# A mixture of experts in tiles of 256 slots, with W_up as the stationary operand and no turn of the hidden rows

### What does this kernel compute?

```python
xn = layernorm(x)                                   # x: 8 x 512 x 128, that is 4096 rows
# the attention part: uv = silu(xn' @ uv_w.T + uv_b), scores squared, out @ o_w.T + o_b
x_flat = xn.reshape(-1, 128)
probs = sigmoid(x_flat @ W_router)                  # 8 experts
topk_probs, topk_idx = top_k(probs, 2)
topk_probs = topk_probs / (topk_probs.sum(-1, keepdims=True) + 1e-6)
combine = zeros(N, 8).at[arange(N)[:, None], topk_idx].add(topk_probs)
out = square(relu(x_flat @ W_sh_up)) @ W_sh_down
for e in range(8):                                  # W_up: 8 x 128 x 512, W_down: 8 x 512 x 128
    h = square(relu(x_flat @ W_up[e]))
    out = out + combine[:, e:e + 1] * (h @ W_down[e])
result = x + attention(xn) + out
```

### What does the change do?

Each expert's slots are filled up to tiles of 256, and there are 39 such tiles. For each tile W_up of its expert (256 KB) is loaded and split, on ScalarE and VectorE, inside the loop; the splits in the attention turns are gone. The pieces of W_up are the stationary operand and the 256 turned rows move, so the product comes out with the hidden index on the partitions, and the four turns of the hidden rows are gone. ScalarE takes relu from PSUM straight into `hid_t` and squares one half, VectorE the other. The lags of the pipeline are 1, 2 and 3 tiles, and a step holds two row turns, twelve up matmuls and two down products of four pieces. GpSimd sends two results a step. Of the step functions only the new lines are shown.

```diff
-SLOT_TILES = TOPK * NT + NE
+PAIR = 2
+TILES = (TOPK * NT * P + NE * (PAIR * P - 1)) // (PAIR * P)
+SLOT_TILES = PAIR * TILES
...
-        wup_hi, wup_lo = sb("wup_hi", [P, NE, H], F32R), sb("wup_lo", [P, NE, H], F32R)
+        w_hi, w_lo = sb("w_hi", [P, 2, H], F32R), sb("w_lo", [P, 2, H], F32R)
+        region = sb("region", [P, (B - 2) * TOPK * T])
+        w_raw = region[:, 0:4 * H].rearrange("p (b h) -> p b h", b=4)
...
-        hid, hid_t = cut(9344, (2, H)), cut(10368, (2, H))
+        hid_t = cut(9344, (2, HC, PAIR * P))
...
+        P_SX, P_UP, P_Y = (banks[0], banks[7]), (banks[1:3], banks[3:5]), banks[5:7]
...
+        LAG_UP, LAG_DN, LAG_BACK = 1, 2, 3
+        STEPS = TILES + LAG_BACK
+        UNROLL = 4
+        IN_LOOP = TILES // UNROLL - 1
...
-            def load_up(r):
-                if r >= 2:
-                    sp.wait_ge(w_lo_made, r - 1)
-                sp.dma_start(stage[:, r % 2, :], w_up[r - 1]).then_inc(ld_w[r], 16)
...
-            load_up(1)
-            load_up(2)
             sp.wait_ge(zeros_set, 1)
             sp.dma_start(slots_in_v, zeros[:, :].unsqueeze(1).broadcast_to([P, SLOT_TILES, ROW_W])).then_inc(zero_filled, 16)
-            for r in range(3, ROUNDS):
-                load_up(r)
 
             sp.wait_ge(routed, 1)
             for e in range(0, NE, 2):
                 sp.dma_start(wdn[:, e:e + 2], w_down[e:e + 2].rearrange("e (c p) d -> p e c d", p=P)).then_inc(ld_wdn, 16)
 
 
+            ids = [sp.alloc_register(f"up_expert{k}") for k in range(UNROLL)]
...
+            def owners(first, n):
+                sp.load(ids[:n], owner[0:1, ds(first, n)])
+                return [sp.snap(r, min_val=0, max_val=NE - 1) for r in ids[:n]]
...
+            def load_up(j, e):
+                sp.dma_start(w_raw[:, j % 4, :], w_up[ds(e, 1)].rearrange("a p h -> p (a h)")).then_inc(ld_w[j % 4], 16)
...
+            def load_slots(j, at):
+                sp.dma_start(slot_x[:, j % 2], slots_in_v[:, at, :]).then_inc(ld_slots[j % 2], 16)
...
+            for j, e in enumerate(owners(0, UNROLL)):
+                load_up(j, e)
             for lane in range(IN_FLIGHT):
                 sp.wait_ge(tokens_sent[lane], 16 * TOPK * NT // IN_FLIGHT)
...
-                sp.dma_start(slot_x[:, h], slots_in_v[:, at, :]).then_inc(ld_slots[h], 16)
...
+            for j in range(2):
+                load_slots(j, slice(PAIR * j, PAIR * j + PAIR))
...
+            with sp.Fori(0, IN_LOOP) as i:
+                experts = owners(i * UNROLL + UNROLL, UNROLL)
+                for j in range(UNROLL):
+                    sp.wait_ge(sx_turned, i * UNROLL + (j + 1))
+                    sp.wait_ge(dest_made, i * (PAIR * UNROLL) + PAIR * (j + 1))
+                    load_slots(j, ds(i * (PAIR * UNROLL) + PAIR * (j + 2), PAIR))
+                    sp.wait_ge(w_lo_made, i * UNROLL + (j + 1))
+                    load_up(j, experts[j])
...
-                if 3 <= route < LAST:
-                    weights_hi(2 * route - 5)
-                    weights_hi(2 * route - 4)
...
             def step(s, j, _):
                 if s.exists():
                     act.wait_ge(sx_turned, s.plus(1))
                     if s.is_at_least(2):
...
+                        act.wait_ge(up_done, s.plus(-2, by=2))
+                    act.copy(sx_hi[:, j % 2, :], P_SX[j % 2][:, 0:PAIR * P]).then_inc(sx_hi_made, 1)
+                    act.wait_ge(ld_w[j % 4], s.back(j % 4).plus(16, by=4))
+                    act.copy(w_hi[:, j % 2, :], w_raw[:, j % 4, :]).then_inc(w_hi_made, 1)
                 n, h = s.back(LAG_UP), (j - LAG_UP) % 2
                 if n.exists():
...
                     if n.is_at_least(2):
...
+                        act.wait_ge(dn_done, n.plus(-2, by=2))
+                    for m in range(2):
+                        act.wait_ge(up_done, n.plus(m + 1, by=2))
+                        act.activation(hid_t[:, h, 2 * m:2 * m + 2, :].rearrange("p c s -> p (c s)"), P_UP[h][m][:, :], ACT.Relu)\
+                           .then_inc(relu_done, 1)
+                    act.wait_ge(relu_done, n.plus(1, by=2))
+                    kept = hid_t[:, h, 0:2, :].rearrange("p c s -> p (c s)")
+                    act.activation(kept, kept, ACT.Square).then_inc(hid_a_made, 1)
 
             expert_steps(act, step)
...
-                link(route_chain, dve.tensor_scalar(tiles_i[:, :], run[:, 15 + NT, :], float(P - 1), None, ALU.add))
-                link(route_chain, dve.tensor_scalar(tiles_n[:, :], tiles_i[:, :], 7, None, ALU.logical_shift_right))
+                link(route_chain, dve.tensor_scalar(tiles_i[:, :], run[:, 15 + NT, :], float(PAIR * P - 1), None, ALU.add))
+                link(route_chain, dve.tensor_scalar(tiles_n[:, :], tiles_i[:, :], 8, None, ALU.logical_shift_right))
...
-                if 3 <= route < LAST:
-                    weights_lo(2 * route - 5)
...
             def step(s, j, _):
                 if s.exists():
                     dve.wait_ge(sx_hi_made, s.plus(1))
...
+                    dve.tensor_tensor(sx_lo[:, j % 2, :], P_SX[j % 2][:, 0:PAIR * P], sx_hi[:, j % 2, :].bitcast(F32),
                                       ALU.subtract).then_inc(sx_lo_made, 1)
...
+                    dve.wait_ge(w_hi_made, s.plus(1))
+                    dve.tensor_tensor(w_lo[:, j % 2, :], w_raw[:, j % 4, :], w_hi[:, j % 2, :].bitcast(F32),
+                                      ALU.subtract).then_inc(w_lo_made, 1)
+                n, h = s.back(LAG_UP), (j - LAG_UP) % 2
                 if n.exists():
...
+                    dve.wait_ge(relu_done, n.plus(2, by=2))
+                    kept = hid_t[:, h, 2:4, :].rearrange("p c s -> p (c s)")
+                    dve.tensor_tensor(kept, kept, kept, ALU.mult).then_inc(hid_b_made, 1)
+                n = s.back(LAG_DN)
+                if n.exists():
+                    for half in range(PAIR):
+                        k = (j - LAG_DN) % 2 * PAIR + half
+                        dve.wait_ge(dn_done, n.plus(half + 1, by=PAIR))
+                        if n.is_at_least(2):
+                            dve.wait_ge(returned[k], n.back((j - LAG_DN) % 2).plus(0, by=8))
+                        w_at = (j - LAG_DN) % UNROLL * PAIR + half
+                        times = row_sum[:, w_at, 1:2]
+                        dve.tensor_scalar(slot_y[:, k, :], P_Y[half][:, 0:D], times, None, ALU.mult).then_inc(y_made, 1)
+                if s.exists():
+                    pair = slice(j % UNROLL * PAIR, (j % UNROLL + 1) * PAIR)
                     row_of = row_sum[:, pair, 0]
...
+                    if s.is_at_least(1):
+                        dve.wait_ge(dest_made, s.plus(0, by=PAIR))
+                    dve.tensor_tensor(row_sum[:, pair, :], slot_x[:, j % 2, :, 0:2], slot_x[:, j % 2, :, SENT_W:ROW_W], ALU.add)\
+                       .then_inc(row_summed, PAIR)
+                    dve.wait_ge(row_summed, s.plus(PAIR, by=PAIR))
+                    dve.scalar_tensor_tensor(spare_row[:, :], row_of, 0.0, cst[:, C_ROW:C_ROW + SLOT_TILES][:, ds(s.plus(0, by=PAIR), PAIR)],
+                                             ALU.is_equal, ALU.mult).then_inc(dest_parts, PAIR)
+                    dve.wait_ge(dest_parts, s.plus(PAIR, by=PAIR))
+                    dve.tensor_tensor(dest[:, pair], row_of, spare_row[:, :], ALU.add).then_inc(dest_made, PAIR)
             expert_steps(dve, step)
...
-            def step(s, j, experts):
...
+                first = s.back(LAG_DN)
+                there = [k for k in range(UNROLL) if first.back(-k).exists()]
+                regs = [id_regs[k] for k in there]
+                pe.load(regs, owner[0:1, ds(first.back(-there[0]).plus(0), len(regs))])
+                ids = dict(zip(there, [pe.snap(r, min_val=0, max_val=NE - 1) for r in regs]))
+                return [ids.get(k) for k in range(UNROLL)]
...
+            def step(s, j, dn_e):
                 if s.exists():
...
+                    pe.wait_ge(ld_slots[j % 2], s.back(j % 2).plus(16, by=8))
                     if s.is_at_least(2):
                         pe.wait_ge(sx_lo_made, s.plus(-1))
...
+                    for t in range(PAIR):
+                        last = pe.transpose(P_SX[j % 2][:, t * P:(t + 1) * P], slot_x[:, j % 2, t, X0:X0 + D], ident)
+                    last.then_inc(sx_turned, 1)
                 n, h = s.back(LAG_UP), (j - LAG_UP) % 2
                 if n.exists():
                     pe.wait_ge(sx_lo_made, n.plus(1))
+                    pe.wait_ge(w_lo_made, n.plus(1))
                     if n.is_at_least(2):
...
+                        pe.wait_ge(relu_done, n.plus(-2, by=2))
+                    for c in range(HC):
+                        of = slice(c * P, (c + 1) * P)
+                        last = product(P_UP[h][c // 2][:, c % 2 * PAIR * P:(c % 2 + 1) * PAIR * P], w_hi[:, h, of], w_lo[:, h, of],
+                                       sx_hi[:, h, :], sx_lo[:, h, :])
+                        if c % 2 == 1:
```

(143 more changed lines are left out.)

27 lines of the change are left out of this document (1 added, 26 removed).

### What did one profiled run look like?

One profiled execution on the slowest core, in us unless ns is written; L12 is line 12 of the kernel. 1 busy time (PEld: TensorE's weight loads), 2 busy tenths in 40 slices (PEclk: granted clock), 3 DMA queues, 4 the chain that ended last, 5 costly groups with the idle time before them and its releaser, 6 DMA issues.

```text
span 401.3 us, 7289 instructions
## 1 busy us (share of the span) xinstructions
PE 368.1 (92%) x1966; PEld 279.6 (70%) x1967; DVE 231.2 (58%) x594; ACT 237.6 (59%) x447; POOL 153.9 (38%) x155
## 2 busy tenths in 40 slices
PE   1789999969989999999977999999999999999991
PEld 1565687556566665656635999999999999999740
DVE  3787467687887767848662333333334334333676
ACT  0764995743665746665444666666666676676420
POOL 3004600000077877777600343444444434445100
PEclk9978999989999999999998999999999999999998
DMA  6999200000012222148110222222222222221596
GB/s 179 291 289 240 50 2 0 0 1 2 0 47 73 68 80 75 47 108 246 53 29 18 64 56 60 59 67 60 57 69 60 56 64 66 58 68 33 163 298 188
DMA packets 50594, 34.53 MB, mean 86 GB/s; under 512 B 6032, under 2 KB 46864, under 8 KB 50576
## 3 DMA queue, kind: packets, MB, share of 16 engines
q1 hardware_dynamic: 44256, 23.77, 24.1%
q0 software_dynamic: 4352, 8.99, 6.8%
q10 hardware_dynamic: 1968, 1.55, 1.2%
HBM read 17.83 MB, written 16.47 MB: 85 GB/s over the span
## 4 chain that ended last, share of the span: by engine, by line
PE 73%; DVE 11%; ACT 8%; issue 4%; DMA 2%; ACTq 1%; POOL 0%; DVEq 0%; SPq 0%
PE bank L1281 16%; PE bank L1009 10%; PE bank L1010 9%; PE bank L1011 9%; PE bank L1262 8%; PE bank L1103 8%; PE bank L1089 4%; ACT base_qk L482 3%; PE bank L1109 3%; PE bank L1255 2%; PE bank L1066 2%; DVE work L756 2%; DVE qk_lo L767 1%; DVE work L762 1%; ACT work L477 1%
## 5 line engine op out<-in xcount | busy, mean ns | idle before, releaser
L996 POOL DMA_INDIRECT results<-work,dest x72 | 68.6, 953 | 105.6 <-DVE work L911 103.7
L987 POOL DMA_INDIRECT slots_in<-work,slot_i x64 | 70.0, 1094 | 79.3 <-issue 77.6
L1281 PEld LDWEIGHTS bank<-wdn,work 128*128 128x128 f32 x576 | 75.1, 191 | 6.0
L1281 PE MATMUL bank<-wdn,work 128*128 x576 | 75.7, 274 | 0.0
L911 DVE TENSOR_SCALAR work<-bank,row_sum 128x128 f32<-128x128 f32 x72 | 25.3, 351 | 83.8 <-PE bank L1281 83.8
L1103 PE MATMUL bank<-kern,v 128*128 128x512 f32 x128 | 58.7, 593 | 0.0
L592 ACT ACTIVATE work<-bank 128x512 f32<-128x512 f32 x72 | 43.0, 598 | 15.2 <-PE bank L1262 15.2
L598 ACT ACTIVATE work<-bank 128x512 f32<-128x512 f32 x72 | 43.0, 597 | 8.3 <-PE bank L1011 2.7
L1262 PE MATMUL bank<-cst,work 128*128 128x128 f32 x288 | 43.4, 273 | 0.0
L586 ACT CAST sx_hi<-bank 128x128 fp32r<-128x128 f32 x72 | 19.0, 265 | 31.6 <-PE bank L1255 31.6
L1103 PEld LDWEIGHTS bank<-kern,v 128*128 128x128 f32 x128 | 22.7, 190 | 20.6 <-issue 20.6
(11 more groups left out here) (162 smaller groups left out, 656.4 us busy)
## 6 DMA issues: line engine op xcount, KB each, us to landing
slots_in<-zeros SPq DMA_DIRECT2D x1, 4752.0 KB, 24.3
slot_x<-slots_in SPq DMA_DIRECT2D x36, 132.0 KB
work<-in_L_ffn_W_up SPq DMA_DIRECT2D x8, 256.0 KB, 3.2
wdn<-in_L_ffn_W_down SPq DMA_DIRECT2D x4, 512.0 KB, 7.1
wup_hi<-results SPq DMA_DIRECT2D x8, 256.0 KB, 4.7
wup_lo<-results SPq DMA_DIRECT2D x8, 256.0 KB, 5.3
out<-x_all SPq DMA_DIRECT2D x8, 256.0 KB, 2.8
results<-work,dest POOLq DMA_INDIRECT x72
```

Source lines behind the costliest of these rows:

```text
L987: pool.indirect_dma_start(slots_in, bass.IndirectOffsetOnAxis(slot_i[:, k, t:t + 1], 0), xs1[:, t, at], None, element_offset=k * 2).then_i ...
L996: pool.indirect_dma_start(results, bass.IndirectOffsetOnAxis(dest[:, at:at + 1], 0), slot_y[:, k, :], None).then_inc(returned[k], 16)
L1281: last = pe.matmul(P_Y[h][:, 0:D], hid_t[:, h, rows], wdn[:, of, c, :].rearrange("p a d -> p (a d)"), start=(c == 0), stop=(c == HC - 1))
```

### What were the times without the change?

| what | value |
|---|---|
| median of 3 executions | 400.84 us (400.46 to 404.61) |
| the profiled execution, its own time / span | 403.12 us / 401.3 us |
| granted TensorE clock, mean | 0.979 |
| expert stage (first turn of slots to last row eviction) | 213.2 to 371.8 us |
| PE, ACT, DVE, POOL busy in the stretch 215 to 300 us (85 us) | 84.9, 56.8, 31.1, 34.3 us |
| ScalarE relu and square of a tile's 512 columns | 597 ns each |
| ScalarE copy sx_hi, VectorE sx_lo, 128 columns | 265 and 292 ns |
| VectorE eviction of 128 rows | 351 ns |
| VectorE row bookkeeping (L917, L920, L923), for 2 tiles | three of about 160 ns, 0.72 us in all |
| VectorE on 128x256 elements of float32 | 424 to 427 ns |
| ScalarE copy wup_hi, 128x512 | 614 ns |
| slot_x load, issued at 280.83 us | 132 KB; the DMA traffic peaks between 282 and 283 us |

### Faster or slower?

Faster: a run takes 2.6% less time than it did.

The changed kernel takes 392.2 us (median of 10 executions, 390.87 to 393.18) against 402.67 us before, timed beside it (399.93 to 404.85): a ratio of 0.9743, 95% interval 0.9712 to 0.9773. The forecast was 391 us, 383 to 400.

What follows compares the result with a forecast made beforehand. The two-buffer slot loop was to bound the expert stage at about 3.7 us a tile: 39 x 3.7 plus 5 us of fill, 149 us, 9 us less, with perhaps 1 us from attention. Forecast 391 us, range 383 to 400.

Steps and rivals of the forecast that it cites:

- TensorE's sum: Expert stage, TensorE's work for a new 256-slot tile: 0.22 + 1.41 + 1.78 = 3.4 us, against 4.27 for the old pair.
- the four hidden turns: Old 128-slot tile on TensorE: about 0.46 us, so removing them takes away 0.92 us for each 256 slots.
- the three up products: Old 128-slot tile on TensorE: three 512-column products, put at about 0.68 us.
- The slot loop: Expert stage: with two buffers, a slot load waits for VectorE's bookkeeping, which allows about 3.7 us a tile.
- The estimate of 2.4 us until a released load lands: Slot loads of the expert stage: 2.4 us from the end of VectorE's bookkeeping until the load lands.
- The three tiles more: Expert stage: 39 tiles in place of 36 old pairs, included in TensorE's 133 us.
- The strongest way to end slower: VectorE's order of waits and loads slowed by 256 KB of weights: 4.1 us a tile, kernel 407 us; chance of slower 0.06.
- Fill and drain: Start and end of the expert stage: 5 us of fill added to 39 x 3.7 us.
- the weight splits that left the attention turns: Attention part, where TensorE is full: their removal may give 1 us.
- forecast of 9 us for the stage: Expert stage: 39 x 3.7 plus 5 us of fill is 149 us, 9 us less than the earlier 158.

### Why was the prediction right, and where its terms were off?

The main cause: the kernel is 10.5 us faster because TensorE, which set the pace of the expert stage (busy for 84.9 of 85 us there), no longer turns the hidden rows, eight turns or 0.87 us for each 256 slots. The step for 256 slots fell from 4.33 us (two tiles of 2.16) to 3.71, and 39 of them replace 36. With the hidden turns alone left out of the kernel before (the down products then get other operands) it took 385.4 us in place of 401.9, and a tile 1.71 us in place of 2.14 where nothing else held it. With eight idle turns put back into each step of the changed kernel, and nothing else, it took 416.6 us in place of 392.2, more than the kernel before.

**TensorE's sum, 3.4 us a tile, was right.** It was made of two turns, twelve products of 256 columns at the distance seen in the value projection, and the down products. The changed kernel never shows it, since its steps are held by something else, but with VectorE's row bookkeeping moved ahead of its evictions the step is 3.43 us. Two parts of the old tile were read loosely: by the distance between starts the four hidden turns take 0.36 us (281.88 to 282.24), not 0.46, and the three up products 0.78 (to 283.02), not 0.68. Their sum, 1.14 us, is right, and without the turns the tile is 0.43 us shorter.

**The slot loop, forecast at 3.7 us a tile, was the limit, and measured 3.71.** A slot load may be issued only when VectorE's bookkeeping is done, and the turn two steps later needs it, so the loop goes over two tiles: one TensorE step until the last down product (3.59 us where the step begins after a wait, 278.68 to 282.27), then the last eviction and the bookkeeping (1.24), the issue (0.24), and the load until the next turn starts (2.38), 7.45 us for two. The terms that the prediction names don't give its 3.7: a step of 3.4, 1.3 until the bookkeeping is done and 2.4 until the load lands are 7.1 us for two, 3.55 a tile, and would have put the time near 385 us. What they lack is 0.35 us for two tiles: the step that begins after a wait is 3.59 and not 3.4, issue and load take 2.49 and not 2.4, and 0.13 us pass from the landing to the turn; the bookkeeping gives back 0.06. So the mechanism was foreseen, and the exact 3.7 was partly luck. The kernel with only the bookkeeping moved took 382.3 us, so the loop costs 9.9 us of what the change could bring (8.5 by the ratios to the kernel before). The estimate of 2.4 us until a released load lands was close: 0.24 + 2.25. The Trainium skill, "DMA: Bandwidth & Descriptors", section "Anatomy of one DMA — SWDGE (gpsimd) path", gives a DMA a fixed cost of about 2.0 us and then 436 GB/s, for loads that GpSimd issues; an estimate from it for 132 KB is 2.3 us. The trace, where SyncE issues them, agrees with a median of 2.2 us.

**The three tiles more cost the full step.** 39 tiles of 256 hold 6 more tiles of 128 than the 72 before. With 36 steps in place of 39 the changed kernel took 381.4 us, 10.8 less, so nothing of them is hidden behind other work.

**The strongest way to end slower didn't come.** It needed 4.1 us a tile, by VectorE's order of waits and loads slowed by 256 KB of weights a tile. The order of waits cost what was forecast and no more. Without the weight loads in the loop the kernel took 390.7 us, with a step of 3.70 us: the stream costs 1.5 us of 392 at most, and by the ratios to the kernel before (0.9753 and 0.9743) nothing.

**Two small terms were off.** Fill and drain were put at 5 us: the stage is 151.3 us, 39 x 3.71 and 6.6 us, because the first steps take 5.2, 4.4, 4.3 and 4.9 us. In the first the up products start 2.28 us after the turns (211.02 to 213.30), when the first weights are split. From 213 to 218 us the granted clock is 0.50, the level of 1.2 GHz, after 8 us (205 to 213) in which TensorE was busy for 3.45, and the up products stand 0.21 us apart in place of 0.12. The third and fourth step wait for slot loads of 2.89 and 4.26 us. And the weight splits that left the attention turns were to give about 1 us. They gave nothing: from the output turn of sequence 0 to that of sequence 5 the kernel before takes 125.1 us (69.78 to 194.88) and the changed one 124.9 (68.02 to 192.90), and between 100 and 195 us TensorE is busy for 93.45 us in both, while VectorE's busy time falls from 73.8 to 67.9 us. Of the 2.2 us by which the slots are turned earlier 1.8 arose before 70 us, and aren't the change's to claim: in the kernel before without its hidden turns, whose attention part is unchanged, the same mark came at 68.14 us.

**How the sum closes.** The kernel before spends 36 x 4.33 = 156 us in steps. At TensorE's 3.43 us, 39 steps are 134, which is 22 less, the three added tiles included; the slot loop gives back 39 x 0.28 = 11; the slower start of the stage another 4 (6.6 against 3 us of fill). That leaves 7 us, the difference of the two stages (158.7 and 151.3), and the earlier start of the stage, which isn't the change's, brings the spans to 9.5 us apart. So the forecast of 9 us for the stage and 1 for the attention turns met a difference of 7.4 and 0.2 in the profiles, and 391 lies so near to 392.2 in part by luck. That the medians are 10.5 us apart, with an interval of 9.1 to 11.6 us, the profiles explain only as far as this.

Left open: why single slot loads take so long. The one issued at 225.59 us took 4.26 us, at a granted clock of 1.00, and one at 238.58 us in the kernel with 36 steps 4.21. The two kernels without weight loads in the loop whose chains were read (the changed one without its stream, and the old one without its hidden turns) have none above 3.06 us in them, and the four with the stream have one each of 3.3 to 4.3 us; so the stream may have a part in it, but with one profile of each this isn't shown.

### What carries over to other kernels?

Before work is taken off the engine that sets the pace, work out the loops that come next: with two buffers, two steps can't be shorter than the way from a turn to the release of its buffer and the load after it, here (3.6 + 1.2 + 0.2 + 2.4) / 2 = 3.7 us a step. Only the first of these terms is TensorE's work, so less work there shortens such a step only by half. It can be cheap to open the loop, since what counts is when the buffer is released, not how busy the engine is that releases it: three small instructions moved ahead of a wait gave nearly as much again as the whole change (8.5 to 9.9 us, and 10.5). And a larger tile is paid for in padding: three tiles more, at a full step each, were 11 us.

### What did the runs show of the hardware beyond that?

TensorE starts more slowly after a wait for a load. In the changed kernel the first up product follows the turns of the slots by 0.31 us (286.13 to 286.44) where TensorE had waited for a slot load, and by 0.14 us (282.27 to 282.41) where it had not. Of the ten turns with such a wait nine have 0.28 to 0.33 us, one 0.19. With the bookkeeping moved ahead most steps have 0.13 or 0.14, but one in four, at the turn of the unrolled loop, has 0.24 to 0.28 without a wait in the view; the cause of the delay isn't shown.

So the idle time in the profile isn't the whole price of a wait. The turn at 286.13 us has an idle time of 0.25 us ahead of it, but comes 3.86 us after the one before, 0.43 us more than the 3.43 of a step that doesn't wait, and the next step loses 0.17 us more at its start. The step that begins with the wait then takes about 3.6 us without any wait within it, which was easily taken for TensorE's own need.

A load of 132 KB had the same median of 2.2 to 2.3 us from issue to landing with and without 256 KB of weights behind it in each step; single ones took up to 4.26 us.
